# Attention's queue: order of the score operands' fills, the first weight loads and the second batch's spill

## What was changed

On SyncE's queue, the first pair's two transfers are issued alone and waited for; then those of pairs 1 to 7 follow; then the 8 gate loads; then the spill. Before, pairs 0 to 3 came first, then the gate loads, the spill, and pairs 4 to 7. What is moved, and what every other engine does, stays the same.

```diff
             sp.wait_ge(s["mlay_out"], 16 * 2 * 2 * BC)
-            for u in range(SLOTS // 2):
+            fill(sp, 0)
+            sp.wait_ge(fill_in[0], 32)
+            for u in range(1, SLOTS):
                 fill(sp, u)
             sp.wait_ge(vpiece_ok, 2)
             for n in range(AHEAD):
                 load(n)
...
             spill_second(0)
-            for u in range(SLOTS // 2, SLOTS):
-                fill(sp, u)
             for b in range(BC):
                 sp.dma_start(mden[:, b, :], ...).then_inc(md_in, 16)
```

## The computation

```python
def _L1_xattn_ref(target, source, target_mask, source_mask, Wq, bq, Wk, bk, Wv, bv):
    q = jnp.einsum('oc,bct->bot', Wq, target) + bq[None, :, None]
    k = jnp.einsum('oc,bcs->bos', Wk, source) + bk[None, :, None]
    v = jnp.einsum('oc,bcs->bos', Wv, source) + bv[None, :, None]
    q, k, v = (a.reshape(b, HEADS, HEAD_DIM, -1) for a in (q, k, v))
    dot = jnp.einsum('bhdt,bhds->bhts', q, k) / math.sqrt(HEAD_DIM)
    mask = target_mask[:, :, :, None] * source_mask[:, :, None, :]
    dot = mask * dot - (1.0 - mask) * NEG
    amap = jax.nn.softmax(dot, axis=-1) * mask
    return jnp.einsum('bhts,bhds->bhdt', amap, v).reshape(b, HEADS * HEAD_DIM, t)
...
x = x + jnp.tanh(g_xattn[1]) * _L1_xattn_ref(_layernorm(x), ctx_2048, mask, mask, ...)
x = x + jnp.tanh(g_ffn[1]) * _L1_ffn_ref(_layernorm(x), gate_up_proj, down_proj)
```

## Baseline

| | us |
|---|---|
| time, median of 3 runs (range) | 412.19 (411.95 to 412.96) |
| the profiled execution's own time | 411.75 |
| its span on the slowest core (core 3) | 410.0 |
| spans of the other cores | 402.4 to 408.4 (core 7: 408.4, core 4: 408.3) |
| PE busy / DVE / ACT / POOL on core 3 | 361.1 / 264.7 / 176.1 / 186.7 |
| first score tile to the last, core 3 | 239.0 to 334.8 |

### Profiler output for the unedited kernel

How to read it: one execution, slowest core, us unless ns; L and a number is a source line. 1 busy time by engine, 2 the same in 40 slices (tenths; PEclk the granted TensorE clock), 3 DMA queues, 4 the chain that set the end, 5 groups by cost and what they waited for, 6 DMA issues and landing times. The chain is left out here.

```text
span 410.0 us, 5654 instructions; the slowest of 8 cores (402.4 to 410.0 us)
## 1 busy us (share of the span) xinstructions
PE 361.1 (88%) x1842; PEld 256.9 (63%) x1842; DVE 264.7 (65%) x472; ACT 176.1 (43%) x324; POOL 186.7 (46%) x191
## 2 busy tenths in 40 slices
PE   0889998989899999999999569799899989779796
PEld 0779897868788788889898444333333332457584
DVE  3477678777533474564165329778888984789472
ACT  1351220544433350525023306778787777535070
POOL 2557867529102131221020426648988543338531
PEclk9999999999999999999999867579999999869899
DMA  6799995043975538521014392879776411446031
GB/s 146 158 242 267 219 236 203 2 157 95 314 206 138 149 119 239 160 76 70 2 51 141 101 258 107 210 214 233 203 197 145 117 42 48 115 197 205 2 153 51
DMA packets 28449, 61.38 MB, mean 150 GB/s; under 512 B 5238, under 2 KB 5366, under 8 KB 27648
## 3 DMA queue, kind: packets, MB, share of 16 engines
q1 hardware_dynamic: 26260, 56.07, 49.0%
q10 hardware_dynamic: 2160, 4.96, 4.1%
HBM read 51.76 MB, written 9.61 MB: 150 GB/s over the span
## 5 line engine op out<-in xcount | busy, mean ns | idle before, releaser
L1508 DVE TENSOR_REDUCE att_nmax<-att_psS 128x1 f32<-128x512 f32 x128 | 79.6, 681 | 21.3 <-PE att_psS L1438 21.3
L1372 ACT ACTIVATE att_pt<-att_psB 128x512 f32<-128x512 f32 x128 | 69.6, 602 | 22.9 <-PE att_psB L1449 14.8
L1438 PE MATMUL att_psS<-att_qk 56*128 56x512 f32 x128 | 55.1, 517 | 12.8 <-DMA att_qk<-att_lay 7.6
L764 POOL TENSOR_TENSOR moe_hid<-moe_hid,cwb 128x512 f32<-128x512 f32 (+1 forms) x15 | 19.5, 1306 | 80.0 <-DVE moe_hid L1030 56.0
L1449 PE MATMUL att_psB<-att_qk 56*128 56x512 f32 x128 | 54.3, 510 | 1.5 <-ACT att_pt L1372 1.5
L1438 PEld LDWEIGHTS att_psS<-att_qk 56*128 56x128 f32 x128 | 24.0, 209 | 50.3 <-DVE att_nmax L1508 28.4
L412 PE MATMUL mix_psY<-mix_kv,mix_skew 128*128 128x288 f32 (+3 forms) x256 | 46.9, 340 | 2.7 <-DVE mix_z L541 1.5
L1262 POOL TENSOR_TENSOR att_qk<-att_mrow,ident 4x512 fp32r<-4x512 f32 x32 | 33.0, 1031 | 31.9 <-ACT att_mrow L1329 30.7
L412 PEld LDWEIGHTS mix_psY<-mix_kv,mix_skew 128*128 128x128 f32 x256 | 42.7, 200 | 7.7 <-issue 2.2
L1030 DVE TENSOR_TENSOR moe_hid<-moe_psU,moe_act_g 128x512 f32<-128x512 f32 (+1 forms) x18 | 10.7, 599 | 35.5 <-issue 19.7
L831 ACT ACTIVATE moe_act_g<-moe_psG 128x512 f32<-128x512 f32 (+1 forms) x18 | 9.4, 526 | 55.8 <-PE moe_psG L858 55.8
(11 more groups left out here) (314 smaller groups left out, 865.4 us busy)
## 6 DMA issues: line engine op xcount, KB each, us to landing
mix_skew<-taps_pad SPq DMA_DIRECT2D x28, 256.0 KB, 12.0
att_qk<-att_lay SPq DMA_DIRECT2D x32, 224.0 KB
gu_raw<-in_moe_gu SPq DMA_DIRECT2D x4, 1536.0 KB, 9.1
ffn_gu_raw<-in_ffn_gu SPq DMA_DIRECT2D x16, 256.0 KB, 8.0
ffn_gu_raw<-in_ffn_gu SPq DMA_DIRECT2D x8, 512.0 KB, 7.0
moe_dn_raw<-in_moe_dn SPq DMA_DIRECT2D x4, 768.0 KB, 9.4
att_lay<-moe_k_hi SPq DMA_DIRECT2D x12, 256.0 KB, 7.6
cwb<-cw_rows SPq DMA_DIRECT2D x12, 256.0 KB
```

The source lines that it names most:

```text
L764: pool.tensor_tensor(hid[:, j % 2, part], hid[:, j % 2, part], cwb[:, u % 2, c, cols], ALU.mult).then_inc(hid2_ok, 1)
L1372: act.activation(pt[:, e % PTS, k, 1 - j, :], psB[(8 * e + i) % 3][:], ACT.Exp).then_inc(exp_ok, 1)
L1438: pe.matmul(psS[n % 3][:], operand(u, j, 0)[:, cols], operand(u, j, 1), start=True, stop=True).then_inc(s_ok, 1)
L1508: dve.tensor_reduce(nmax[:, u % 2, j * P // 2 + k:j * P // 2 + k + 1], psS[n % 3][:], AX.X, ALU.max, negate=True).then_inc(max_ok, 1)
```

## A guess before measuring

Attention's start was taken to wait only for the queue of fills. Core 3 gains about 5.6 us, core 7 2.0 to 2.5; the slowest core falls some 3.6, taken as 3.3: 408.9 us, range 406.3 to 412.0.

## Measured

The kernel now needs 0.7% less time.

The changed kernel takes 409.34 us (median) against 412.01 for the kernel before, a ratio of 0.993 (95% interval 0.9903 to 0.9958). By the ratio that is about 2.9 us less (1.7 to 4.0), by the medians 2.7, where 3.3 were forecast; it lies in the forecast's range and direction. The profiled execution's own time is 409.34 us; its slowest core is now core 4 with 407.6 us, and the others lie between 399.5 and 406.8.

The account below looks back on a forecast made before the run.

Parts of the forecast that it names:

- The first pair alone lands after 5.5 us instead of 9.1: Start of attention: 448 KB alone land sooner, minus 3.5 us on core 3, perhaps minus 2.5 on core 7.
- "lone" 256 KB transfer of 3.7 us: Basis of the landing estimate: a lone 256 KB transfer landed in 3.7 us, one among eight in 8.3.
- Pair 4's wait, 2.6 us on core 3: TensorE's idle after the second pair, pair 4 issued behind the spill: minus 2.6 us on core 3, about nothing on core 7.
- core 3's 5.6 us: Core 3's whole forecast gain, about 5.6 us, to a span of 404.4 us.
- 0.5 us for pair 1 being issued later: Pairs 1 and 2 issued some 5 us later; pair 1 should land just in time, 0.5 us set aside.
- A shift passes to the end: Behind the first pairs, VectorE and TensorE pace the scores, so a shift should pass to the end.
- The slowest core: Core 7 gains 2.0 to 2.5 us, to about 406, and becomes slowest; the slowest core falls by about 3.6 us.
- its allowance for later waits: Part of the slowest core's 3.6 us or so is lost in later waits on transfers, so 3.3 is taken.
- The strongest way to the other side: Seven fills at once delay pair 1; late gates and spill hold pair 8 and first weight split: about 414 us.

Follow-up runs that it names:

- the second profile: The changed kernel run once more with no edit, against the kernel before: ratio 0.9933 (0.9907 to 0.9959), median 409.10 us.

## Afterwards

### Why the prediction was right in its sum and wrong in several of its steps

**The main cause.** The kernel is 2.9 us faster because the first pair's operands travel alone. With the wait behind the first pair put in and the old order of the rest kept, the kernel took 408.72 us, ratio to before 0.9933 (0.9901 to 0.9966), the same as for the whole change, 0.993. With the new order and no wait, it took 411.84 us, ratio 1.0011 (0.9987 to 1.0035), no gain that the runs show.

**The first pair alone lands after 5.5 us instead of 9.1: right as a number, by luck in its working.** From issue to first score tile the mean of the cores is 5.57 us, where it was 8.09 before (9.1 to the landing was core 3, the worst). With one pair behind it, it was 7.19 us. What follows on the queue costs the first transfer time even though it is issued later: with three pairs and then weight loads behind it, 1,118 KB had moved before the first pair's 448 KB counted as there, and 588 KB with none. The page "DMA: Bandwidth & Descriptors" of the Trainium skill, section "Queues, rings and completion order", says that a transfer is split over up to 16 engines, that each takes its pieces in ring order, and that completion is not first in, first out for the issuing engine. The trace agrees as far as bytes of later transfers landed ahead of the first pair's last ones; by what steps they got ahead, no run here shows.

The 5.5 us were scaled from a "lone" 256 KB transfer of 3.7 us, and that was a misreading. The 3.7 us belong to spills of `moe_k_hi`, and SyncE issued six spills of 256 KB within 3.4 us there (219.5 to 222.9 us on core 3). The same view of the kernel before has two 256 KB transfers that were issued 2 us apart, and they landed in 2.5 us:

```profile
rows<-x SPq DMA_DIRECT2D x2, 256.0 KB, 2.5
```

The estimate held, but not for the reason that it gave.

**Pair 4's wait, 2.6 us on core 3, is removed and that is gain: the first half right, the second wrong.** The wait is gone: pair 3 to pair 4 takes 5.1 us in the mean instead of 5.9. But it was long on core 3 only, 0.8 us in the mean of the cores, and no time came of it that the timed runs show, with the lone pair or without: the new order alone can have gained 0.5 us at most. When the wait was left in beside the lone pair, pair 4 started 1.6 to 1.7 us later, pair 6 0.7 to 1.0 and the end 0.4 to 1.0, against the two profiles of the changed kernel, which is less than the timed runs resolve. So what was counted as 2.6 of core 3's 5.6 us comes to 1 us or less by these figures.

**0.5 us for pair 1 being issued later: not needed.** In neither profile of the changed kernel does a core's TensorE wait for any fill but the first pair's.

**A shift passes to the end, since VectorE and TensorE pace the scores: wrong, in both directions.** This step left out TensorE's clock, which has two levels here, 2.4 and 1.2 GHz in the records. First the shift grew: before, the clock was at half for most of the query projection, after TensorE had stood idle for the first fill (2.7 us on core 0, 5.0 on core 3). With the change, the six cores whose wait was 0.4 to 1.2 us did the projection at the full clock, at 0.23 us per matmul instead of 0.43; core 1, which still waited 3.2 us, did not. That made 4.1 us out of 2.5 at the fourth score tile. With the 0.8 us of pair 4 it was 4.9. Then it shrank: the clock goes to half again 13 to 17 us into the stage, as it did before at 16 to 21, and stays there to 32 to 44 us (36.5 to 41.2 before). In that stretch scores and maxima alone lose little, since VectorE paces them (pair 1 to pair 2 took 4.9 to 5.0 us on every core of both kernels, however much of it ran at half clock), but the first products with the values do, 1.93 us for eight matmuls instead of 1.06. The changed kernel starts them at 30 to 34 us, before it was 34 to 38, so on three of its cores two or three groups fall in, not one. Two of these cores took 16.9 us from pair 4 to pair 6, against 13.1 in the mean before. In all, pair 6 came 3.4 us earlier and the end 3.0 (3.7 and 3.7 in the second profile).

That this second loss is the clock's is read from matmul durations and the granted clock, not from a run that changed the clock alone. The reading is the same in all seven profiles of the kernels and their variants: cores with a half-clock stretch of 27 us took 16.9 to 17.2 us from pair 4 to pair 6, those with 17 to 20.5 us took 12.7 to 14.2. With redundant matmuls added to keep TensorE busy, the clock fell 5.4 us later in the mean, but it was still at half when the products began on every core, and the kernel, at a ratio to before of 0.997 (0.9933 to 1.0007), does not tell the clock from another cause. So it stays the best reading, not a shown cause. What makes the half-clock stretch last 17 us on one core and 27 on another stays open as well: stretches of 27 us were found on one or two cores in every profile but that of the kernel before, also in that of the new order without the wait behind the first pair, so they do not hang on that wait.

**The slowest core.** Core 3 was forecast at 404.4 us and came to 404.5, but by chance: it reached the stage 2.3 us earlier than in the profile before, and in stage time it gained 3.2 us, not 5.6. Core 7, expected to be the slowest at 406, came to 399.9, having started 4 us earlier; in stage time it gained 4.4 us where 2.0 to 2.5 were forecast. The slowest was core 4, which the forecast did not look at, though it stood at 408.3 us before, beside core 7's 408.4. It reached the stage late and then lost 4.5 us between pairs 8 and 9, after VectorE had waited for 8 KB of denominators (9.40 us on the chain). Nor is the slowest core a fixed one: in the four executions of the changed kernel that count, it was core 4, 7, 3 and 4. The forecast's sum, 3.3 us, agreed with the measured 2.9 because a gain that it did not know of and a loss that it did not know of nearly cancelled, and its allowance for later waits covered the rest.

**The strongest way to the other side**, pair 1, the first feed-forward weights (the gates) and the spill late behind seven fills, for some 414 us, did happen as far as the gates go: they landed 11.7 us after issue instead of 8.1 in the mean of the cores. Nobody waited for them: the last of the eight was there 28 to 30 us into the stage, and GpSimd first reads them at 39 to 43 us.

### What to carry to other kernels

Where an engine waits for the first transfer of a stage, issue that one alone and wait for it before the next: three pairs of 448 KB and then weight loads behind the first pair's 448 KB cost it 2.5 us, one pair 1.6. Do not price a removed wait by its length on the worst core; look at all cores, and at what comes after it: here a wait of up to 2.6 us on one core, and 0.8 in the mean, was worth nothing that the timed runs show. A wait of TensorE is paid twice when what follows runs at half clock, as 2.5 us became 4.1 here, so read the granted clock of the matmuls behind the wait before and after; and work moved earlier can move into a half-clock stretch.

### What the runs showed of the hardware that had not been expected

- The profile counts TensorE as busy for 5.00 of 5.00 us in three stretches in a row on core 0 of the changed kernel, while its granted clock stayed 0.50. The ends of matmuls are modelled in the profile, so this busy time does not say that the engine was working at its peak. The page "TensorE: Matmul & The Clock Gate" of the Trainium skill, section "What's actually happening", says that the default is the throttled state and that activity releases it; in these stretches a busy time of 5.00 us in the profile did not go with a release. The matmuls there use 56 of 128 rows for the scores and 32 of 128 columns for the products with the values.
- A transfer of 8 KB took 9.40 us from its issue to its use, with fills and weight loads issued just before and behind it (core 4 of the changed kernel); in the kernel before it took 8.66 us on core 3.
- Behind three companions of the first pair, it made no difference whether weight loads or four more pairs followed: 8.09 us and 7.81 to the first score tile.
